# Dense expert steps placed behind every second group and among the combine's sums, and fetches into free buffers

**Profiler page.** How to read it: one execution, slowest core, us unless ns; L and a number is a source line. 1 busy time by engine, 2 the same in 40 slices (tenths; PEclk the granted TensorE clock), 3 DMA queues, 4 the chain that set the end, 5 groups by cost and what they waited for, 6 DMA issues and landing times.

```text
span 684.2 us, 10978 instructions
## 1 busy us (share of the span) xinstructions
PE 570.2 (83%) x3594; PEld 420.0 (61%) x3594; DVE 461.9 (68%) x1400; ACT 255.4 (37%) x510; POOL 322.0 (47%) x378
## 2 busy tenths in 40 slices
PE   2646887999999999999999999888665889999593
PEld 1324666766866865865866866765323568887362
DVE  3773863875897897897797798655644445555286
ACT  2221511453552552552562561352262435553000
POOL 1902501402502762661671671674765246677483
PEclk9575999999999999999999999989878799999797
DMA  9999940000000020020020020020924445632892
GB/s 333 375 296 338 385 147 0 1 1 1 0 1 1 10 92 0 6 93 0 0 98 0 0 86 3 1 67 26 352 71 139 140 141 185 192 112 101 328 378 77
DMA packets 45271, 78.29 MB, mean 114 GB/s; under 512 B 3941, under 2 KB 35723, under 8 KB 44720
## 3 DMA queue, kind: packets, MB, share of 16 engines
q1 hardware_dynamic: 34976, 55.56, 23.9%
q0 software_dynamic: 7104, 16.98, 7.1%
q10 hardware_dynamic: 3152, 5.26, 2.2%
HBM read 37.09 MB, written 43.98 MB: 118 GB/s over the span
## 4 chain that ended last, share of the span: by engine, by line
PE 51%; DVE 22%; issue 8%; POOL 6%; ACT 6%; DMA 4%; DVEq 0%; POOLq 0%; ACTq 0%
PE ps L683 7%; PE ps L755 6%; PE ps L766 4%; PE ps L834 4%; PE ps L969 4%; PE ps L929 3%; PE ps L945 3%; PE ps L728 3%; PE ps L823 2%; DVE KT L1243 2%; PE ps L782 2%; PE ps L993 2%; PE ps L791 2%; ACT store_c L514 2%; POOL xdisp L1630 2%
## 5 line engine op out<-in xcount | busy, mean ns | idle before, releaser
L1630 POOL DMA_INDIRECT xdisp<-send,slots x84 | 87.0, 1036 | 27.1 <-issue 27.1
L1641 POOL DMA_INDIRECT routed<-mix_gy,mix_where x64 | 62.8, 981 | 41.4 <-issue 29.2
L514 ACT ACTIVATE store_c<-ps 128x1024 f32<-128x1024 f32 x64 | 61.3, 1026 | 56.1 <-PE ps L823 55.9
L766 PE MATMUL ps<-w_sb,hT 128*128 128x256 f32 x256 | 61.9, 392 | 2.2 <-DVE hT L1191 2.2
L755 PE MATMUL ps<-x1hi,w13hi 128*128 128x256 f32 x256 | 60.3, 317 | 3.2 <-DVE hT L1191 3.1
L1566 POOL TENSOR_TENSOR rstdA<-mvA,ln_eps 128x2 f32<-128x2 f32 x8 | 1.6, 196 | 130.0 <-DVE mvA L1099 130.0
L766 PEld LDWEIGHTS ps<-w_sb,hT 128*128 128x128 f32 x256 | 48.1, 195 | 14.9 <-issue 5.0
L683 PE MATMUL ps<-xT,win 128*128 128x256 f32 (+1 forms) x192 | 53.7, 428 | 4.0 <-DMA win<-in_w_in 1.4
L1591 POOL TENSOR_TENSOR rs<-rs,mhalf 128x20 f32<-128x20 f32 x16 | 56.6, 3554 | 0.6
L755 PE MATMUL ps<-x1lo,w13hi 128*128 128x256 f32 x256 | 51.9, 285 | 0.0
L755 PE MATMUL ps<-x1hi,w13lo 128*128 128x256 f32 x256 | 51.7, 284 | 0.0
(11 more groups left out here) (237 smaller groups left out, 1292.4 us busy)
## 6 DMA issues: line engine op xcount, KB each, us to landing
routed<-send SPq DMA_DIRECT2D x1, 12288.0 KB, 78.1
mix_wex<-routed SPq DMA_DIRECT2D x7, 1536.0 KB, 9.1
xdisp<-send SPq DMA_DIRECT2D x1, 8832.0 KB, 45.8
mix_gx<-xdisp SPq DMA_DIRECT2D x16, 552.0 KB, 4.2
mix_wex<-in_wexp SPq DMA_DIRECT2D x1, 6144.0 KB, 19.8
xtok<-in_x SPq DMA_DIRECT2D x1, 2048.0 KB, 18.2
w13raw<-in_w SPq DMA_DIRECT2D x2, 1024.0 KB, 20.9
out<-mix_lnE ACTq DMA_DIRECT2D x8, 256.0 KB, 2.1
```

The source lines that it names most:

```text
L514: nc.scalar.activation(prob[n % 2][:, 2 * p:2 * p + 2, :], ps[:, 3 + 2 * p:5 + 2 * p, :], ACT.Exp)\
L766: last = mm(halves(bank[1])[:, t, :], hT[:, h, t * P:(t + 1) * P], w2_sb[:, h, :], start=h == 0, stop=h == HT - 1)
L1630: Gp.indirect_dma_start(out=xdisp, out_offset=bass.IndirectOffsetOnAxis(ap=to[:, t, k:k + 1], axis=0), in_=row[:, t, :], in_offset=None, b ...
L1641: Gp.indirect_dma_start(out=routed, out_offset=bass.IndirectOffsetOnAxis(ap=where[:, j, i:i + 1], axis=0), in_=gy[:, j % YBUF, i, :], in_o ...
```

**Timings so far.**

| quantity | value |
| --- | --- |
| median of three runs | 681.02 us |
| the profiled execution, own time | 686.05 us |
| its span in the profile | 684.2 us |
| TensorE matmul busy, share of the span | 570.2 us, 83% |
| VectorE busy | 461.9 us, 68% |
| GpSimd busy | 322.0 us, 47% |
| mean granted TensorE clock | 0.92 of full speed |
| 64 scatters into `routed`, busy, idle ahead of them | 62.8 us, 41.4 us |
| 7 fetches of `routed`, each, issue to landing | 1536 KB, 9.1 us |

**Reference program.**

```python
def _L1_ffn_ref(x, w_gate, w_shared_up, w_shared_down, w_up, w_down):
    TOPK = 6
    CAP = 128
    ...
    x_flat = x.reshape(-1, C)
    su = x_flat @ w_shared_up
    y_s, g_s = jnp.split(su, 2, axis=-1)
    shared = jax.nn.silu(g_s) * y_s @ w_shared_down
    scores = jax.nn.sigmoid(x_flat @ w_gate)
    _, topk_idx = jax.lax.top_k(scores, TOPK)
    ...
    x_disp = jnp.zeros((E, CAP, C), x.dtype).at[flat_e, pos].set(x_flat[token_ids], mode='drop')
    up = jnp.einsum('ecd,edh->ech', x_disp, w_up)
    g_r, v_r = jnp.split(up, 2, axis=-1)
    h_r = jax.nn.silu(g_r) * v_r
    out_r = jnp.einsum('ech,ehd->ecd', h_r, w_down)
    y_ts = out_r[flat_e, pos_c]
    y_ts = jnp.where(valid[:, None], y_ts, 0.0)
    routed = (y_ts.reshape(N, TOPK, C) * w[:, :, None]).sum(axis=1)
    return (shared + routed).reshape(B, T, C)
...
x = _layernorm(x + _L1_ffn_ref(x, ...), axis=-1)
```

**Modification.** The dense steps leave the turns of the groups and become steps of their own: Q is up, gates and hidden values of one dense step, D its product down. Step Q.k stands behind X.(2k+3); seven pairs of Q and D lie between the groups, the others behind the last group, five Qs and six Ds of them behind the first sums of the combine (E). The dense batch moves from the first to the seventh place of the combine. The gates are transposed into bank 7, which the fourth expert of a group also writes, so that from group 3 on a group's product down waits for the dense step before it. The fetches of the combine get seven buffers instead of four in turn: rows of `gx`, `gy`, three quarters of the weights, and `x3T`; each waits for the last use of its own buffer instead of for all dense steps. ScalarE issues the stores of the output between its Q steps. In the diff, the hunks that only declare semaphores, take the old calls out, or move a function unchanged are left out.

```diff
@@ -46,9 +46,11 @@
 ROW_BANKS = (1, 3, 4, 7)
 RTOK = TOK // ROUNDS
 GROUPS = ET
-XBUF, YBUF, KBUF = 4, 3, 4
+XBUF, YBUF = 4, 3
 DENSE = NB - 1
 LAG = 3
+COMBINE = (0, 1, 2, 3, 4, 5, DENSE, 6)
+SUM_BANKS = (1, 3, 4, 0)
 EARLY = 5
 
 
@@ -219,7 +221,11 @@
         both = d_sb("both", [P, ET, EPT, 2, TOPK])
         gate_dest = d_sb("gate_dest", [P, ET, EPT, 2])
         where = d_sb("where", [P, ET, EPT], U32)
-        back = wex[:, 0:ET, :].rearrange("p (n t a) w -> p n t (a w)", n=KBUF, t=LT)
+        parts = wex[:, 0:ET, :].rearrange("p (n t a) w -> p n t (a w)", n=4, t=LT)
+        in_gx = gx.rearrange("p x e r -> p (x e r)")[:, 0:LT * TOPK * D].rearrange("p (t w) -> p t w", t=LT)
+        in_gy = gy.rearrange("p y e d -> p (y e d)").rearrange("p (t w) -> p t w", t=LT)
+        in_xT = x3T[:, :, 0:TOPK * D]
+        back = [in_gx, in_gy, parts[:, 0], in_xT, parts[:, 1], parts[:, 2], in_gx]
         layers_end = d_sb("layers_end", [P, 320])
         dth = d_sb("dth", [P, 2, L])
         dh = d_sb("dh", [P, 2, L])
...
@@ -322,15 +328,17 @@
                           B.tr""".split()
         LAST = """R.ln1 C.qv R.ln2 R.tr R.logit R.route R.pos C.q S.rest H.0 C.qt R.slot C.s0 C.s1 R.copy T.send C.p0
                   C.s2 H.1 C.p1 C.s3 C.p2 C.p3 C.den C.spread H.2 C.out0 C.out1 C.square""".split()
-        EXPERTS = """R.ln1 R.ln2 X.begin X.0 R.tr R.logit X.1 R.route R.pos X.2 R.gates H.3""".split() + \
-            [f"X.{n}" for n in range(LAG, GROUPS + LAG + 1)]
+        EXPERTS = """R.ln1 R.ln2 X.begin X.0 R.tr R.logit X.1 R.route R.pos X.2 R.gates H.3 X.3 Q.0 X.4 D.0 X.5 Q.1 X.6
+                     D.1 X.7 Q.2 X.8 D.2 X.9 Q.3 X.10 D.3 X.11 Q.4 X.12 D.4 X.13 Q.5 X.14 D.5 X.15 Q.6 X.16 D.6 Q.7
+                     Q.8 D.7 Q.9 D.8 Q.10 D.9 E.0 Q.11 D.10 E.1 Q.12 D.11 E.2 Q.13 D.12 E.3 Q.14 D.13 E.4 Q.15 D.14
+                     E.5 D.15 E.6 E.7""".split()
 
...
@@ -409,13 +417,19 @@
 
             for n in range(YBUF):
                 sp.wait_ge(s_gy[n], 16 * EPT * len(range(n, GROUPS, YBUF)))
-            sp.wait_ge(S["q_dn"], ET)
             for b in range(DENSE):
-                if b >= KBUF:
-                    at(sp, "e_pe", b - KBUF, LT, LT)
-                    at(sp, "e_half", b - KBUF, 1, 1)
+                if b == 0:
+                    sp.wait_ge(S["g_tr"], 2 * GROUPS)
+                    sp.wait_ge(S["g_mt"], 4 * GROUPS)
+                elif b in (2, 4, 5):
+                    sp.wait_ge(S["q_dn"], {2: 4, 4: 8, 5: 12}[b])
+                elif b == 3:
+                    at(sp, "h_up", ROUNDS - 1, 1, 1)
+                elif b == 6:
+                    at(sp, "e_pe", 0, LT, LT)
+                    at(sp, "e_half", 0, 1, 1)
                 rows = routed[b * L * TOPK:(b + 1) * L * TOPK, :].rearrange("(t p k) d -> p t (k d)", p=P, k=TOPK)
-                sp.dma_start(back[:, b % KBUF, :, :], rows).then_inc(s_back[b % KBUF], 16)
+                sp.dma_start(back[b], rows).then_inc(s_back[b], 16)
             for n in range(2):
                 sp.wait_ge(s_out[n], 16 * (NB // 2))
 
...
@@ -623,17 +635,27 @@
                     g_rows(n - 1)
                 if n + 1 < GROUPS:
                     g_half(n + 1, 1)
-                if LAG <= n < GROUPS + LAG - 1:
-                    q_widen(n - LAG + 1)
+
+            def q_step(k):
+
+                q_tanh(k)
+                if k + 1 < ET:
+                    q_widen(k + 1)
+
+            def e_out(s):
+
+                at(act, "e_ln", s, LT, LT)
+                act.dma_start(out[:, COMBINE[s] * LT:(COMBINE[s] + 1) * LT, :], lnE[:, s % 2, :, :])\
+                    .then_inc(s_out[s % 2], 16)
 
             steps["R.gates"] = lambda _: q_widen(0)
             steps["X.begin"] = lambda _: x_begin()
-            steps.update({f"X.{n}": lambda _, n=n: x_step(n) for n in range(GROUPS + LAG + 1)})
+            steps.update({f"X.{n}": lambda _, n=n: x_step(n) for n in range(GROUPS + 1)})
+            steps.update({f"Q.{k}": lambda _, k=k: q_step(k) for k in range(ET)})
+            steps.update({f"E.{s}": lambda _, s=s: e_out(s - 2) for s in range(2, NB)})
             layers(act, steps)
-
-            for s, b in enumerate((DENSE, *range(DENSE))):
-                at(act, "e_ln", s, LT, LT)
-                act.dma_start(out[:, b * LT:(b + 1) * LT, :], lnE[:, s % 2, :, :]).then_inc(s_out[s % 2], 16)
+            e_out(NB - 2)
+            e_out(NB - 1)
 
 
         @block.tensor
@@ -952,6 +974,8 @@
                 if j:
                     pe.wait_ge(S["g_ya"], j)
                     pe.wait_ge(S["g_yb"], j)
+                if j >= LAG:
+                    pe.wait_ge(S["q_h"], (j - LAG) // 2 + 1)
                 for i in range(EPT):
                     k = slice(i * EH, (i + 1) * EH)
                     last = mm(bank[ROW_BANKS[i]][:, 0:D], gh[k, j % 2, :], wex[k, j, 2 * D:3 * D], start=True, stop=True)
@@ -973,11 +997,11 @@
             def q_gates(k):
 
                 pe.wait_ge(S["q_wide"], k + 1)
-                pe.wait_ge(S["g_h"], min(k + LAG, GROUPS))
+                pe.wait_ge(S["g_yb"], min(2 * k + LAG, GROUPS))
                 if k:
                     pe.wait_ge(S["q_h"], k)
                 for t in range(LT):
-                    last = tr(bank[0][:, D + t * P:D + (t + 1) * P], wide[:, k % 2, t, :], ident)
+                    last = tr(bank[7][:, D + t * P:D + (t + 1) * P], wide[:, k % 2, t, :], ident)
                 last.then_inc(S["q_gt"], 1)
 
...
@@ -1000,37 +1024,46 @@
 
             def x_step(n):
 
-                if LAG <= n < GROUPS + LAG:
-                    q_up(n - LAG)
                 if n + 1 < GROUPS:
                     g_turn(n + 1, 0)
-                if LAG <= n < GROUPS + LAG:
-                    q_gates(n - LAG)
                 if n < GROUPS:
                     g_up(n)
                 if 1 <= n <= GROUPS:
                     g_down(n - 1)
                 if n + 1 < GROUPS:
                     g_turn(n + 1, 1)
-                if n > LAG:
-                    q_down(n - LAG - 1)
-
-            steps["X.begin"] = lambda _: x_begin()
-            steps.update({f"X.{n}": lambda _, n=n: x_step(n) for n in range(GROUPS + LAG + 1)})
-            layers(pe, steps, hadamard)
-
-            for b in range(DENSE):
-                pe.wait_ge(s_back[b % KBUF], 16 * (b // KBUF + 1))
+
+            def q_step(k):
+
+                q_up(k)
+                q_gates(k)
+
+            def e_sums(s):
+
+                b = COMBINE[s]
+                if b == DENSE:
+                    return
+                if b == 0:
+                    pe.wait_ge(S["g_ya"], GROUPS)
+                    pe.wait_ge(S["g_yb"], GROUPS)
+                pe.wait_ge(s_back[b], 16)
                 for t in range(LT):
                     n = b * LT + t
                     if n >= 4:
                         pe.wait_ge(S["e_sum"], n - 3)
-                    sums = bank[n % 4][:, 0:D]
+                    sums = bank[SUM_BANKS[n % 4]][:, 0:D]
                     mm(sums, hshared[:, n * P:(n + 1) * P], wex[0:HS, ET, 2 * D:3 * D], start=True, stop=False)
                     for k in range(TOPK // 2):
-                        last = mm(sums, ident, back[:, b % KBUF, t, k * D:(k + 1) * D], start=False,
+                        last = mm(sums, ident, back[b][:, t, k * D:(k + 1) * D], start=False,
                                   stop=k == TOPK // 2 - 1)
                     last.then_inc(S["e_pe"], 1)
+
+            steps["X.begin"] = lambda _: x_begin()
+            steps.update({f"X.{n}": lambda _, n=n: x_step(n) for n in range(GROUPS + 1)})
+            steps.update({f"Q.{k}": lambda _, k=k: q_step(k) for k in range(ET)})
+            steps.update({f"D.{k}": lambda _, k=k: q_down(k) for k in range(ET)})
+            steps.update({f"E.{s}": lambda _, s=s: e_sums(s) for s in range(NB)})
+            layers(pe, steps, hadamard)
 
 
         @block.vector
...
             def e_sum(s):
 
                 if s >= 2:
                     at(dve, "e_ln", s - 2, LT, LT)
                 total = lnE_in[:, s % 2, :, :]
-                if s == 0:
+                b = COMBINE[s]
+                if b == DENSE:
                     dve.wait_ge(S["q_dn"], ET)
                     at(dve, "r_kept", DENSE, 1, 1)
                     V.tensor_tensor(total, halves(bank[6]), xtok[:, tiles(DENSE), :], ALU.add)\
                         .then_inc(S["e_acc"], 1)
                 else:
-                    b = s - 1
                     for t in range(LT):
                         n = b * LT + t
                         dve.wait_ge(S["e_pe"], n + 1)
-                        V.tensor_tensor(lnE_in[:, s % 2, t, :], bank[n % 4][:, 0:D], xtok[:, n, :], ALU.add)\
+                        V.tensor_tensor(lnE_in[:, s % 2, t, :], bank[SUM_BANKS[n % 4]][:, 0:D], xtok[:, n, :], ALU.add)\
                             .then_inc(S["e_sum"], 1)
                     dve.wait_ge(S["e_sum"], (b + 1) * LT)
                     at(dve, "e_half", b, 1, 1)
```

(70 more changed lines are left out.)

**Estimate beforehand.** TensorE sets the expert stage's pace (5.48 us per group), GpSimd's scatters close behind (5.1). First sum about 9 us earlier, yet TensorE ends some 5 us later; the tail loses 1.5: about 4 us slower, 685 us, range 678 to 692.

**Outcome.** The edit cost 1.2% of the run time.

| | before | after |
| --- | --- | --- |
| median | 681.51 us (679.64 to 686.69, 7 runs) | 689.79 us (688.51 to 690.67, 7 runs) |
| span of the profiled execution | 684.2 us | 688.0 us |
| TensorE matmul busy | 570.2 us | 570.4 us |

The kernel became slower: ratio 1.0123, 95% interval [1.0093, 1.0152], 8.3 us by the medians. A second trace of before, with 680.86 us near the median, is therefore the one to set beside the trace of after.

A forecast was written before the change was run, and what follows sets the result against it.

The forecast's parts named there:

- the groups become bound by the scatters: Expert stage: TensorE needs about 4.1 us per group, so scatters (5.1 us) become the limit; gain about 9 us.
- 0.37 us in each of 13 groups: Expert stage: gain per group once the scatters, not TensorE, are the limit; part of about 9 us.
- 4 at the third group: Expert stage: some 4 us gained because the third group's rows no longer wait behind dense step 0.
- the dense steps behind the first sum lengthen the end: Combine, TensorE: five ups with gates and six downs, 15 us, beside sums of about 30 us.
- The idle time of 7.8 us ahead of the sums: Ahead of the first sum: TensorE idles for 8 us after steps 7 to 10 end near 624.
- 1.5 was put in: Combine, TensorE: 1.5 us for a lower clock after the idle time.
- the tail: Behind TensorE's end: loses perhaps 1.5 us, as VectorE is no longer behind.
- The strongest way to the other side: Combine: earlier fetches relieve TensorE's sums, held back by fetches and output stores; sums and dense steps run denser, end about 675 us.

**Why the prediction was right in kind and short in size.**

The main cause: five and a half of the sixteen dense steps were put behind the first sum, on TensorE, which has no gap there, while TensorE was left idle ahead of it. From the first sum to TensorE's end it took 31.6 us in the kernel before (a trace with 680.86 us) and 46.7 us after. Moving just these steps back ahead of the first sum, with all else of the change kept, gave 682.3 us instead of 689.8, level with before (ratio 1.0005, 95% interval [0.9974, 1.0036]).

Point by point, the forecast was 685 us, +4, as a sum of three terms; most of its chance (0.58) stood on a change within 1%, and it was 1.2%.

- It said that the groups become bound by the scatters, and the first sum starts 9 us earlier. The mechanism was right: GpSimd's scatters keep a pitch of 1.28 us, and with fewer dense steps between them the groups wait for their row buffers instead. The waits of after, from 545 to 632 us, show it (the lines on `mix_gy`), and the idle time of TensorE ahead of the first sum:

```profile
PE ps L1055 <- DMA mix_gx<-routed: 7.8, 1, 7.8
ACT mix_gy L603 <- DMA routed<-mix_gy,mix_where: 6.7, 3, 3.8
...
DVE mix_gy L1461 <- DMA routed<-mix_gy,mix_where: 4.1, 2, 2.7
```

  The size was 7.6 us (638.4 to 630.8), not 9.1, and 1.1 of these are only scatters that began earlier (538.9 against 540.0), ahead of all that was moved. The forecast counted 0.37 us in each of 13 groups, 4.8 in all, and 4 at the third group: from the third group's first scatter to the last it took 70.3 us instead of 74.8, and ahead of it GpSimd was idle for 0.8 us instead of 4.6. The sum took the start of the first fetch from a trace in which TensorE had a granted clock of 0.83 from 540 to 560 us; an execution near the median had 1.00 there and its last scatter started 3.1 us earlier. That part of the gain was not there to be had. The forecast added a difference, read from an execution of 686 us, to a median of 681.

- It said that the dense steps behind the first sum lengthen the end by some 15 us. Right: 5 x 2.81 + 0.87 = 14.9 us by the durations in the trace after, and TensorE took 15.1 us longer from the first sum to its end. The idle time of 7.8 us ahead of the sums was forecast as 8. Behind it the first two tiles take 6.4 us instead of 4.2, 2.1 us for the clock, where 1.5 was put in; the kernel before pays 1.9 us of the same, behind a wait of 7.0 us. The granted clock is 0.74 from 630 to 640 and 1.00 in the next window; a tile's six records take 2.86 us at first and 1.49 later, a factor of 1.9, the lower (1.2 GHz) and the full (2.4 GHz) level. The Trainium skill ("TensorE: Matmul & The Clock Gate", Part 1: The HAM clock gate) states that the clock is either at 1.2 or at 2.4 GHz and that the lower one follows idle time; the two durations agree with that, with 1.9 for the 2 between the levels.

- It said that the tail, from TensorE's end to the end of the span, gets 1.5 us shorter, as VectorE would no longer be behind. This step failed: the tail is 10.5 us. It was 10.5 in the trace of before that the forecast read, where the chain runs on VectorE from 653 us on, and 9.0 in the one near the median. VectorE has idle time in most of the combine, but at the end it works through three batches without a gap, because the dense batch, which was first, now stands between the last two batches of sums. The chain leaves TensorE for VectorE at 672.41, 5 us ahead of TensorE's end:

```profile
672.44 0.43 DVE mix_lnE_in L1512
...
675.32 0.70 DVE mix_lnE_in L1506
...
677.01 1.65 DVE mix_lnE L1532 x2
...
679.02 0.42 DVE mix_lnE_in L1512
```

  L1506 is the sum of the dense batch; the last sum of the last batch (L1512) starts at 679.02, 1.5 us after TensorE is done. It isn't the wait for the last dense step: that ends at 673.3, 2 us ahead of L1506, and with all dense steps done ahead of the first sum the tail was 11.3 us. That the place of the dense batch in VectorE's order is what costs is read from the traces and wasn't tried by itself.

With measured terms the sum is -7.6 + 15.1 + 1.5 = +9.0 us, the difference of the spans (688.0 - 679.0); the medians show 8.3. Some of the nearness is luck. In the times of the trace that it read, the forecast put the end at 679 + 9 = 688 us, and the trace after has 688.0, but only because two misses cancel: the first sum came 1.7 us earlier than forecast (630.8, not 632.5), and the tail was 1.5 us longer.

The strongest way to the other side, that fetches and stores had held the sums back and that sums and dense steps run denser together than counted, did not come true: a tile of sums takes 2.12 us at the full clock before and after, and a dense step among them 2.81, as counted. What is true is that dense steps in a row, without sums between them, are slower, 3.38 us each. So placing them among the sums saves some 3 us over five steps, against 7.8 us of TensorE lost ahead of them.

Why did scatters that ended earlier bring nothing? TensorE's work is the same (3594 records in every trace), and it fills nearly all of the time to its end. Even with the dense steps back ahead of the sums, TensorE ended at 668.8 us, against 670.0 before: from 540 us to its end it was idle for about 9 us there and for about 12 before, 7.0 of these ahead of the first sum. The first rows were there at 629.86, and TensorE was in its dense steps until 639.08.

**What to carry to other kernels.**

Where one engine fills most of the time to the end, moving its work across a wait pays only if the work leaves a stretch where that engine is busy for one where it is idle; here it went the other way, from ahead of a wait of 7 us to behind it. Starting a first fetch earlier brought nothing by itself: with the same early fetch the kernel took 689.8 us with dense steps left behind the first sum and 682.3 with all of them ahead of it. Before taking a start time from a trace, compare the time of the traced execution with the median: here the traced one was 5 us longer, and 3 of these sat in the very stretch that the forecast used.

**What was not expected of the hardware.**

The same instructions got different clocks in different executions. At the start of the expert stage the granted clock from 530 to 540 us was 0.84 in the trace after (first line) and 0.50 in the run with two dense steps moved (second line), with no difference between the kernels that early; in the 10 us ahead of it TensorE was busy for 4.75 and for 2.31 us:

```profile
530.00:540.00 10.00, 7.12 (x96) 5.48 (x86) 4.36 (x24) 4.63 (x11) 1.07 (x1) 0.84 0.52 140
```

```profile
530.00:540.00 10.00, 8.64 (x76) 7.07 (x80) 1.24 (x6) 4.10 (x8) 0.00 (x0) 0.50 0.50 147
```

The scatters then began at 538.9 and at 543.9 us. Of these 5.0 us 1.9 were there when the first group began (525.10 and 526.98), and some 3 arose in this stretch. Such shifts are as large as the differences between these kernels; whether they make the spread of the kernel before (678.62 to 687.03 us in 25 runs) wasn't examined.

A scatter's record on GpSimd is short beside its landing: 0.97 us for the record, 2.42 us to the landing of the last one. The Trainium skill ("Perfetto Trace Analysis", DMA Instruction — SWDGE (GPSIMD)) says that the profiler's end for such an instruction is the end of descriptor generation and not of the data movement; the trace agrees, with a record that ends 1.45 us ahead of the landing. It was the pitch of 1.28 us, kept by the last 56 scatters (551.6 to 621.9), that bound the groups.
